# Narrow weights with their halves side by side, slot loads on two queues, and two reorderings, in a gated attention and expert block

### What does this kernel compute?

```python
def xattn(enc, dec):                      # enc: context (1, 1601, 256); dec: (1, 2048, 256)
    a_t = softmax(einsum('bed,btd->bet', enc, dec), axis=-1)
    return einsum('bet,bed->btd', a_t, enc)
def ffn(x, gate_w, gate_b, expert_w, expert_b, out_w, out_b):   # 8 experts, hidden 512
    logits = xt @ gate_w + gate_b
    idx = argmax(logits, axis=-1)
    all_out = einsum('td,edh->teh', xt, expert_w) + expert_b[None]
    sel = einsum('te,teh->th', onehot(idx), all_out)
    return sel @ out_w + out_b
x = x + tanh(g_xattn) * xattn(ctx, layernorm(x))
x = x + tanh(g_ffn) * ffn(layernorm(x), ...)
```

### What does the change do?

Six things change. The high and low halves of the gate weights lie side by side in one tile, so that a tile's logits take four matmuls (two of 16 columns, two of 8) where they took six of 8, and VectorE adds the two halves with one more operation. The bias weights are laid out in the same way: eight matmuls where there were twelve, with 16 output rows for 8, two more small copies into the bias rows and one more memset. Of the 19 slot loads five (turns 3, 5, 7, 9 and 11) are issued by GpSimd. ScalarE and GpSimd take alternate tiles in the first norm, so that both halves of a pair are made at once, and ScalarE copies the first group ahead of the second square root. VectorE computes the second norm's factors of tile 0 ahead of the last part of the probability split. And 20 warming transposes stand where 24 did.

```diff
-        logits_ps = ps[:, G_BANK, 0:NE]
+        logits_ps = [ps[:, G_BANK, h * NE:(h + 1) * NE] for h in range(2)]
+        aside = turns[3:12:2]
 # SyncE
+            sp.wait_ge(ob_zeroed, 1)
-            for h in range(2):
-                sp.dma_start(bias2[h:h + 1, :].rearrange("a (e o) -> a e o", e=NE),
-                             bias_hl[:, h, :]).then_inc(bias_spread, 16)
+            for n in range(4):
+                part, h = n // 2, n % 2
+                sp.dma_start(bias2[n:n + 1, :].rearrange("a (e o) -> a e o", e=NE),
+                             bias_hl[part * NE:(part + 1) * NE, h, :]).then_inc(bias_spread, 16)
-            for s in turns:
+            for s in [s for s in turns if s not in aside]:
                 row = nc.sync.value_load(slot_row[0:1, s:s + 1], min_val=0, max_val=EMPTY0)
                 sp.dma_start(srt[:, s, :], sorted_rows[bass.ds(row, P), :]).then_inc(slot_loaded[s], 16)
 # GpSimd
-                for i in range(XG * g + 2, XG * (g + 1)):
+                for i in range(XG * g + 1, XG * (g + 1), 2):
                     nc.gpsimd.tensor_scalar(ynorm[:, i, :], xt[:, i, :], rs[:, i:i + 1], nmr[:, i:i + 1],
+            pool.wait_ge(slot_row_ready, 2)
+            pool.wait_ge(sorted_out, 16 * NT)
+            for s in aside:
+                row = nc.gpsimd.value_load(slot_row[0:1, s:s + 1], min_val=0, max_val=EMPTY0)
+                nc.gpsimd.dma_start(srt[:, s, :], sorted_rows[bass.ds(row, P), :]).then_inc(slot_loaded[s], 16)
+
             for n, s in enumerate(turns):
                 pool.wait_ge(o_done, n + 1)
                 nc.gpsimd.indirect_dma_start(out_rows, ...
 # ScalarE
-                for i in range(XG * g, XG * g + 2):
+                for i in range(XG * g, XG * (g + 1), 2):
                     nc.scalar.activation(ynorm[:, i, :], xt[:, i, :], ACT.Identity, bias=nmr[:, i:i + 1],
             norm_tiles(0)
+            group_high(0)
             root(1)
-            group_high(0)
             group_high(1)
 # VectorE
                 dve.wait_ge(logits_ready, i + 1)
-                nc.vector.tensor_tensor(lg[:, :], logits_ps, gb[:, :], ALU.add).then_inc(lg_done, 1)
+                nc.vector.tensor_tensor(lg_part[:, :], logits_ps[1], gb[:, :], ALU.add).then_inc(lg_half, 1)
                 if last:
                     place_add(i - 1)
+                dve.wait_ge(lg_half, i + 1)
+                nc.vector.tensor_tensor(lg[:, :], logits_ps[0], lg_part[:, :], ALU.add).then_inc(lg_done, 1)
             residual(0, 0)
+            residual_scale(0, 0)
             prob_low(NF, REST, 0, slice(4 * P, T))
-            residual_scale(0, 0)
 # TensorE
-                g = n // 2
-                if n % 2 == 0:
-                    pe.wait_ge(y_act, 2 * g + 2)
-                else:
-                    pe.wait_ge(y_pool, 2 * g + 2)
+                pe.wait_ge(y_act, n + 1)
+                pe.wait_ge(y_pool, n + 1)
-            keep_warm(24)
+            keep_warm(20)
-                    for part, other in ((eb_hi, ow_hi), (eb_hi, ow_lo), (eb_lo, ow_hi)):
-                        ins = nc.tensor.matmul(ps[0:NE, BIAS_BANK, 0:O], part[:, c, :], other[:, c, :],
-                                               start=m == 0, stop=m == 3 * KH - 1)
+                    for other in (ow_hi, ow_lo):
+                        ins = nc.tensor.matmul(ps[0:2 * NE, BIAS_BANK, 0:O], eb_hl[:, c, :], other[:, c, :],
+                                               start=m == 0, stop=m == 2 * KH - 1)
-                m = 0
-                for k in range(KD):
-                    for part, other in ((0, gw_hi), (0, gw_lo), (1, gw_hi)):
-                        ins = nc.tensor.matmul(logits_ps, y2T[:, b, part, k, :], other[:, k, :], start=m == 0, stop=m == 3 * KD - 1)
-                        m += 1
+                for part, w in ((0, 2 * NE), (1, NE)):
+                    for k in range(KD):
+                        ins = nc.tensor.matmul(ps[:, G_BANK, 0:w], y2T[:, b, part, k, :], gw_hl[:, k, 0:w],
+                                               start=part == 0 and k == 0, stop=part == 1 and k == KD - 1)
                 ins.then_inc(logits_ready, 1)
```

More of the change, by code:

```diff
@@ L138, in bass_flamingo_gated_block @@
         y2T = late[:, 4 * D:8 * D].bitcast(F16).rearrange("p (b s k t) -> p b s k t", b=4, s=2, k=KD)
-        bias_f = late[0:NE, 8 * D:9 * D]
-        bias_hl = late[0:NE, 9 * D:10 * D].bitcast(F16).rearrange("e (s o) -> e s o", s=2)
+        bias_f = late[0:2 * NE, 8 * D:9 * D]
+        bias_hl = late[0:2 * NE, 9 * D:10 * D].bitcast(F16).rearrange("e (s o) -> e s o", s=2)
         rest = 10 * D
@@ L151, in bass_flamingo_gated_block @@
         eb = sb("eb", [P, KH, NE], F32)
-        eb_hi = sb("eb_hi", [P, KH, NE], F16)
-        eb_lo = sb("eb_lo", [P, KH, NE], F16)
-        ob = sb("ob", [NE, O], F32)
+        eb_hl = sb("eb_hl", [P, KH, 2 * NE], F16)
+        ob = sb("ob", [2 * NE, O], F32)
         gw = sb("gw", [P, KD, NE], F32)
-        gw_hi = sb("gw_hi", [P, KD, NE], F16)
-        gw_lo = sb("gw_lo", [P, KD, NE], F16)
+        gw_hl = sb("gw_hl", [P, KD, 2 * NE], F16)
+        lg_part = sb("lg_part", [P, NE], F32)
         gb = sb("gb", [P, NE], F32)
@@ L222, in bass_flamingo_gated_block @@
         O_BANKS = (5, 1, 2, 3)
-        logits_ps = ps[:, G_BANK, 0:NE]
+        logits_ps = [ps[:, G_BANK, h * NE:(h + 1) * NE] for h in range(2)]
         rank_ps = ps[:, R_BANK, 0:NE]
-        count_ps = ps[:, G_BANK, NE:2 * NE]
+        count_ps = ps[:, G_BANK, 2 * NE:3 * NE]
         sorted_rows = nc.dram_tensor("sorted_rows", [NP * REGION + P, ROW], F32, kind="Internal").ap()
@@ L250, in bass_flamingo_gated_block @@
         rz_done, rz_ready, ctxn_hi_done, ctxn_ready = sems("rz_done rz_ready ctxn_hi_done ctxn_ready")
-        bias_acc, bias_step, rest_ready = sems("bias_acc bias_step rest_ready")
+        bias_acc, bias_step, ob_zeroed, rest_ready = sems("bias_acc bias_step ob_zeroed rest_ready")
         wT_scaled, wT_hi_done, wT_lo_done, fold_ready, fold_hi_done, fold_lo_done = sems(
@@ L256, in bass_flamingo_gated_block @@
         y2_ready, y2T_ready, y2T_hi_done, y2T_lo_done = sems("y2_ready y2T_ready y2T_hi_done y2T_lo_done")
-        logits_ready, lg_done, lmax_done, wsel_done, wmax_done, onehot_ready, signed_ready, seen_ready = sems(
-            "logits_ready lg_done lmax_done wsel_done wmax_done onehot_ready signed_ready seen_ready")
+        logits_ready, lg_half, lg_done, lmax_done, wsel_done, wmax_done, onehot_ready, signed_ready, seen_ready = sems(
+            "logits_ready lg_half lg_done lmax_done wsel_done wmax_done onehot_ready signed_ready seen_ready")
         rank_ready, place_added, place_masked, place_ready = sems("rank_ready place_added place_masked place_ready")
@@ L305, in _ @@
             sp.dma_start(ctx[0:REST, NF, :], ctx_rest).then_inc(ctx_loaded, 16)
-            sp.dma_start(ob[:, :], out_b.rearrange("(a o) -> a o", a=1).broadcast_to([NE, O])).then_inc(bias_loaded, 16)
+            sp.wait_ge(ob_zeroed, 1)
+            sp.dma_start(ob[0:NE, :], out_b.rearrange("(a o) -> a o", a=1).broadcast_to([NE, O])).then_inc(bias_loaded, 16)
             sp.wait_ge(empty_ready, 2)
@@ L334, in _ @@
             sp.wait_ge(c_ready, NT)
-            for h in range(2):
-                sp.dma_start(bias2[h:h + 1, :].rearrange("a (e o) -> a e o", e=NE),
-                             bias_hl[:, h, :]).then_inc(bias_spread, 16)
-            nothing = empty[2:P, 0:D].bitcast(F16)
-            sp.dma_start(bias2[2:P, :].rearrange("p (n c) -> p n c", c=2 * D),
-                         nothing.unsqueeze(1).broadcast_to([P - 2, NE * O // (2 * D), 2 * D])).then_inc(bias_spread, 16)
+            for n in range(4):
+                part, h = n // 2, n % 2
+                sp.dma_start(bias2[n:n + 1, :].rearrange("a (e o) -> a e o", e=NE),
+                             bias_hl[part * NE:(part + 1) * NE, h, :]).then_inc(bias_spread, 16)
+            nothing = empty[4:P, 0:D].bitcast(F16)
+            sp.dma_start(bias2[4:P, :].rearrange("p (n c) -> p n c", c=2 * D),
+                         nothing.unsqueeze(1).broadcast_to([P - 4, NE * O // (2 * D), 2 * D])).then_inc(bias_spread, 16)
             sp.wait_ge(slot_row_ready, 2)
             sp.wait_ge(sorted_out, 16 * NT)
-            for s in turns:
+            for s in [s for s in turns if s not in aside]:
                 row = nc.sync.value_load(slot_row[0:1, s:s + 1], min_val=0, max_val=EMPTY0)
@@ L355, in _ @@
                                     base=0, pattern=[[-1, P]], channel_multiplier=1).then_inc(ident_ready, 1)
+            nc.gpsimd.memset(ob[:, :], 0.0).then_inc(ob_zeroed, 1)
             nc.gpsimd.memset(empty[:, :], 0.0).then_inc(empty_ready, 1)
@@ L450, in _ @@
             pool.wait_ge(small_loaded, 80)
-            split_weight(KH, eb[:, :, :], eb_hi[:, :, :], eb_lo[:, :, :])
-            split_weight(KH + 1, gw[:, :, :], gw_hi[:, :, :], gw_lo[:, :, :])
```

(8 more changed lines are left out.)

### Where does the old version spend its time?

How to read it: one execution, slowest core, us unless ns; L and a number is a source line. 1 busy time by engine, 2 the same in 40 slices (tenths; PEclk the granted TensorE clock), 3 DMA queues, 4 the chain that set the end, 5 groups by cost and what they waited for, 6 DMA issues and landing times.

```text
span 213.3 us, 4977 instructions
## 1 busy us (share of the span) xinstructions
PE 196.4 (92%) x1522; PEld 141.9 (67%) x1522; DVE 164.0 (77%) x527; ACT 117.9 (55%) x186; POOL 141.4 (66%) x176
## 2 busy tenths in 40 slices
PE   0987999999999999998999999999999999999940
PEld 0955444444444445877879899999999889776730
DVE  0898599999999999776877776757667884768840
ACT  2369688888888888747135243333545334644400
POOL 2569979589877444904959788888788710276773
PEclk9999999999999999999999999999999999999997
DMA  5989999999100500010124132240413114366421
GB/s 161 370 249 344 308 277 278 256 274 267 52 0 7 189 0 0 3 62 0 30 73 126 46 130 68 83 123 25 123 50 121 57 53 124 105 192 180 145 93 40
DMA packets 24700, 27.11 MB, mean 127 GB/s; under 512 B 2644, under 2 KB 23080, under 8 KB 24682
## 3 DMA queue, kind: packets, MB, share of 16 engines
q1 hardware_dynamic: 22730, 22.40, 37.6%
q0 software_dynamic: 1680, 4.22, 5.4%
q10 hardware_dynamic: 272, 0.26, 0.5%
HBM read 12.65 MB, written 13.76 MB: 124 GB/s over the span
## 4 chain that ended last, share of the span: by engine, by line
PE 66%; DVE 14%; issue 5%; SPq 5%; DMA 4%; ACT 2%; POOL 1%; POOLq 1%; DVEq 0%; ACTq 0%
PE ps L1062 27%; PE ps L1175 23%; PE ps L1151 4%; PE ps L1315 3%; SPq L345 3%; DMA p_lo<-sorted_rows 2%; SPq L346 2%; DMA xr<-in_x_dram 2%; DVE stat L654 2%; PE ps L1094 2%; PE ps L1077 2%; PE ps L1185 2%; PE ps L1195 1%; PE ps L1289 1%; POOL out_dram L490 1%
## 5 line engine op out<-in xcount | busy, mean ns | idle before, releaser
L1175 PE MATMUL ps<-cT_hi,p_hi 128*128 128x256 f16 x208 | 56.0, 272 | 0.0
L1175 PE MATMUL ps<-cT_hi,p_lo 128*128 128x256 f16 x194 | 52.8, 272 | 0.0
L1175 PE MATMUL ps<-cT_lo,p_hi 128*128 128x256 f16 x194 | 52.8, 272 | 0.0
L394 POOL TENSOR_TENSOR p_lo<-prob,p_hi 128x1024 f16<-128x1024 f32 (+1 forms) x12 | 25.5, 2128 | 16.5 <-ACT p_hi L542 16.4
L469 POOL TENSOR_SCALAR stage<-stage 128x512 f32<-128x512 f32 x16 | 23.9, 1493 | 17.8 <-ACT prob L570 10.3
L537 ACT ACTIVATE prob<-ps,nbias 128x2048 f32<-128x2048 f32 (+1 forms) x13 | 25.6, 1967 | 11.6 <-DVE nbias L740 8.7
L490 POOL DMA_INDIRECT out_dram<-p_lo x19 | 18.8, 990 | 19.7 <-DVE p_lo L980 16.0
L737 DVE TENSOR_REDUCE smax<-ps 128x1 f32<-128x2048 f32 (+1 forms) x12 | 27.5, 2289 | 2.5 <-PE ps L1094 2.2
L757 DVE TENSOR_TENSOR p_lo<-prob,p_hi 128x1024 f16<-128x1024 f32 (+2 forms) x15 | 28.4, 1896 | 1.1 <-ACT p_hi L542 1.1
L542 ACT ACTIVATE p_hi<-prob 128x2048 f16<-128x2048 f32 (+1 forms) x13 | 24.8, 1909 | 0.4
L1062 PE MATMUL ps<-yT_hi,cT_hi 128*128 128x512 f16 (+1 forms) x88 | 22.6, 379 | 0.0
(11 more groups left out here) (183 smaller groups left out, 457.1 us busy)
## 6 DMA issues: line engine op xcount, KB each, us to landing
sorted_rows<-empty SPq DMA_DIRECT2D x4, 2201.5 KB, 22.9
stage<-in_L_ffn_expert_w_t_dram SPq DMA_DIRECT2D x8, 512.0 KB, 4.1
p_lo<-sorted_rows SPq DMA_DIRECT2D x19, 129.5 KB, 2.4
xr<-in_x_dram SPq DMA_DIRECT2D x3, 512.0 KB, 6.5
ctx<-in_ctx_dram SPq DMA_DIRECT2D x1, 1536.0 KB
stage<-in_ctx_t_dram SPq DMA_DIRECT2D x1, 768.0 KB, 8.8
stage<-in_ctx_t_dram SPq DMA_DIRECT2D x1, 577.0 KB, 9.5
xr<-in_x_dram SPq DMA_DIRECT2D x2, 256.0 KB, 4.3
```

The costliest lines, as they stand in the source:

```text
L394: nc.gpsimd.tensor_tensor(p_lo[:, bass.ds(j, 1), POOL_T:T].rearrange("p a t -> p (a t)"), prob[:, b, POOL_T:T], p_hi[:, bass.ds(j, 1), POO ...
L1175: ins = nc.tensor.matmul(ps[:, C_BANKS[b], 0:D], left[0:right.shape[0], j, bass.ds(i * P, P)], right, start=j == 0 and m == 0, stop=j == N ...
```

### How long did it take before?

| what | before |
| --- | --- |
| time, median of 3 | 214.84 us |
| the profiled execution, its own time | 215.45 us |
| its span | 213.3 us |
| TensorE busy | 196.4 us (92%) |
| VectorE busy | 164.0 us (77%) |
| ScalarE busy | 117.9 us (55%) |
| GpSimd busy | 141.4 us (66%) |
| granted TensorE clock, mean | 0.994 |
| chain that ended last | TensorE 66%, VectorE 14%, issue 5%, SyncE queue 5%, DMA 4%, ScalarE 2% |

### What was expected?

TensorE was taken to bound the kernel until the first output scatter, GpSimd after it. Start -0.25, middle +0.6, logits -0.65 and tail -0.67 made about -1.0 us: 213.9 us, 8 in 10 within 213.1 to 214.8.

### Faster or slower?

The edit cost 0.97% of the run time.

The changed kernel takes 217.09 us (median of 5 runs, 216.58 to 217.12); the kernel before takes 214.86 us beside it (5 runs, 214.74 to 215.0). The ratio is 1.0097, with a 95% interval of 1.0083 to 1.011: the change makes the kernel 2.2 us slower.

What follows compares the result with a forecast made beforehand.

Steps and rivals of the forecast that it cites:

- the middle: From the bias products to the second stage near 120 us: 0.6 us lost, before the logits' gain.
- another 0.2 us: VectorE's extra addition per tile, near 105 and 120 us where TensorE waits for VectorE: 0.2 us lost in all.
- the order of tile 0's factors: Before the first logits: factors hold up the long subtraction while ScalarE takes a root, about 0.45 us lost.
- The start: First norm: the ninth tile's pair, one tile on each engine, can begin half a microsecond sooner; 0.25 us gained.
- the tail: Output scatters: five loads on GpSimd make the late slot load come early and remove the hole; 0.67 us gained.
- the logits: Gate logits: two fewer matmuls save 0.06 us per tile, over eleven TensorE-bound tiles 0.65 us gained.
- The bias products' four matmuls: Middle: they save 0.4 us, which the split of the last context tile absorbs.
- hole: Among the output scatters: the eighth waited 0.97 us where 0.30 is usual, after a slot load issued late.
- the strongest rival: GpSimd's five loads at 3 us each overrun the gap, first scatter 4 us late, about 218 us; slower: 0.12.

### Why was the prediction wrong?

The main cause, about half of the 2.2 us lost, is a meeting of two engines. The change adds one VectorE operation of 0.2 us to the choice of the expert. That alone, put into the kernel before, lengthened one stretch of the second stage by 1.07 us and the time from 214.87 to 215.76 us: it moved a sum of eight columns on VectorE, both of whose inputs lie in SBUF, from 0.02 us before GpSimd began a subtraction of 1.16 us to 0.16 us after. The sum then took 1.02 us instead of 0.16, and TensorE waited for what hangs on it. With the gate part undone in the changed kernel (six logit matmuls and one addition for four and two) the stretch was 14.10 us again, in place of 15.15. The rest of the loss stands in two reorderings (the first copy ahead of the root at the start, and tile 0's factors ahead of the long subtraction) and in the loads on GpSimd, which lengthen the end. With the gate part, the two orders and the loads all undone, the kernel took 215.47 us, 1.0017 times the kernel before (0.9995 to 1.0039).

The times alone don't rank the parts. With one part undone the kernel took 216.30 us (gate), 216.42 (root), 216.27 (factors) and 216.16 (loads), 0.7 to 0.9 us less each and 3.2 us together, which is more than was lost; the changed kernel was not run again beside them. The ranking rests on the stretches of the traces.

The Trainium skill, "SBUF — State Buffer", section "SBUF: two separate sides", states a rule that bears on this: VectorE and GpSimd share a pair of ports as "an exclusive lock, not a bandwidth split", which a VectorE operation with two SBUF inputs needs when GpSimd reads SBUF, and whoever starts first holds it for the whole instruction. The traces agree for GpSimd's subtraction, which has two inputs: the held sums end 0.02 us after it, and VectorE's operations with a PSUM input run beside it at 0.41 and 0.42 us. For GpSimd's scaling they don't, as told at the end.

Point by point:

- **The forecast of 213.9 us.** It came out at 217.09, on the other side. The main step that failed is the middle: 0.6 us was to be lost there, of which "another 0.2 us" for the extra addition near 105 and 120 us. It lost 0.55 us up to tile 3, nearly all by the order of tile 0's factors (forecast 0.45, and 0.52 when that order alone was undone), and 1.07 us to the addition, all of it near 120. The addition was priced by its own length, and what GpSimd does in those microseconds was not read: the kernel before had already two VectorE operations of eight columns that took 0.98 and 0.57 us on its chain near 104 us, both beside GpSimd. The start and the tail failed too: in the traces the middle is off by 1.0 us, the start by 1.0, the logits by 0.4 to 0.5 and the tail by 1.1 (0.67 not gained, 0.44 lost).
- **The start, forecast to gain 0.25 us.** It lost 0.66 us in the profiled execution, counted from the arrival of x (0.75 by the stamps), and 0.2 to 0.6 us in three others with the same order. The prediction looked at the tiles near 17 us and passed over the swap of the root and the first copy near 10 us. With the root ahead again the score products began 20.20 us after x, as before: the loss was the swap, and the pair norms gained nothing. ScalarE's first copy of that group still stands behind its four tiles.
- **The bias products' four matmuls, forecast to be absorbed.** They were. The second stage's first residual stands 66.63 us after the score products began, 66.62 before.
- **The logits, forecast to gain 0.65 us.** The size was off. A tile in the steady stretch takes 4.52 us instead of 4.57, as forecast, but one tile, at the turn into TensorE's second round of the loop, took 4.74 to 4.79 us in each of the four traces with the four logit matmuls, for a reason that stays open, so that only 0.15 to 0.25 us were left from the transposes of tile 6 to the first scatter.
- **The tail, forecast to gain 0.67 us.** Against the profiled execution the row of scatters did get shorter, from 24.06 to 23.31 us. But that execution took 215.45 us where the median is 214.86, a difference of about one hole, and the forecast set its gain against the median. A middle run most likely has no such hole: 17 of the kernel's 28 later runs took 214.6 to 215.2 us and the other eleven 215.3 or more; no trace of a quick one was kept. The loads fitted, as forecast, and the strongest rival (loads that overrun the gap) didn't come about: GpSimd had 3.9 us to spare. They added 0.44 us after the last scatter, which the prediction had not considered. With all loads on SyncE again the kernel took 216.16 us, 0.9 less; some 0.5 us of that no trace shows.

The steps in the traces, 0.75 + 0.55 + 1.07 less 0.15, are 2.2 us at the first scatter; the 0.44 us at the end would make it 2.65, and spans differ by that much (215.4 us in the middle runs after, 212.7 in a middle run before). The time differs by 2.23 only, as it stands 2.2 us above the span before and 1.7 after. This difference was 1.6 to 1.9 us in every run of the five kernels with the extra addition and 2.0 to 2.3 in every run of the others, so an effect read from traces can come out up to 0.5 us smaller in the time. Why is not shown.

### What carries over to other kernels?

A short operation on VectorE with two SBUF inputs isn't priced by its length while GpSimd works in SBUF: look up what GpSimd does in those microseconds, above all where an order of 0.02 us decides, and add small operations only with that in hand. A hole in one trace is worth its length only if the profiled execution is a usual one, so compare its own time with the median first. And a reordering on an engine that is "waiting anyway" must be read for what it puts behind the new wait: both swaps here put the chain's own work behind it, which cost 0.2 to 0.66 us at the start and 0.52 us in the second stage.

### What did the runs show of the hardware that was not expected?

The hold depends on what GpSimd does. Behind GpSimd's subtraction of two tiles (1.16 us) VectorE's operation was held to its end: the long ones ended 0.00 to 0.03 us after it in all eight traces. Behind GpSimd's scaling of one tile (1.49 us) it was held for the first 0.63 us, and near 105 us once more up to the end. Of the kernel before, GpSimd's timeline and VectorE's:

```profile
103.32 1.15 POOL L471 TENSOR_TENSOR prob<-stage,prob 128x512 f16<-128x512 f32 x1
104.44 1.49 POOL L469 TENSOR_SCALAR stage<-stage 128x512 f32<-128x512 f32 x1
```

```profile
103.48 1.01 DVE L835 TENSOR_TENSOR placing<-placing,onehot 128x8 f32<-128x8 f32 x1
104.42 0.65 DVE L812 SCALAR_TENSOR_TENSOR wsel<-lg,lmax,desc 128x8 f32<-128x8 f32 x1
...
105.30 0.23 DVE L819 SCALAR_TENSOR_TENSOR signed<-wsel,wmax,sign 128x8 f16<-128x8 f32 x1
105.44 0.51 DVE L821 TENSOR_SCALAR onehot<-wsel,wmax 128x8 f16<-128x8 f32 x1
```

The first ends at 104.49, with GpSimd's subtraction (104.47); the second at 105.07, 0.63 us into an operation that lasts until 105.93. The third, 0.86 us into it, takes its usual 0.23 us. The fourth begins 1.00 us into it and ends at 105.95, with it, in 0.51 us where 0.22 is usual; its inputs are one tile and one column, so it isn't only operations with two full inputs that are held. All eight traces show the same. The second hold isn't there each time: near 118.8 us an operation 1.23 us into a scaling took its usual 0.23 us. Here the measurement differs from the rule quoted above, by which the hold would last the whole instruction; why the hold ends and comes back is open. In the trace none of these shows as a wait: the held operation is only longer than its kind.

TensorE's warming transposes at the start run at two paces at one granted clock (1.00 in all those microseconds): 20 of them took 4.50 us in four executions (the changed kernel, and it with the root, with the loads and with all four parts undone) and 4.10 to 4.12 us in two (with the gate part and with the factors undone).

Two things stay open: why the first tile in the loop's second round takes 4.74 to 4.79 us with the four logit matmuls, where the others take 4.52, and 4.57 to 4.63 with six, where they take 4.57, and why the span ends 0.4 us later after the last scatter when direct loads were issued by GpSimd. Both stood in every trace of their kind, four each, and no run took them apart.
